# A graph network's edge ring with six slots in place of four

## The edit

`SLOTS` goes from 4 to 6, so every ring of the supertiles has six slots, three semaphores count the loads of pairs in place of two, indices are laid out five supertiles ahead in place of three, and a round of the loop has six supertiles (312 rounds in the three layers, in place of 468). The tiles `wlow`, `wpart` and `wsel`, which the prologue needs while it splits the weights, become views of `msg_all` behind the attribute buffers. SyncE reads the window bases of two supertiles ahead of each pair of loads, where it read four at each round's start.

```diff
--- before.py
+++ after.py
@@ -42,7 +42,7 @@
 PARTS = 3
 PICK = PARTS * WIN
 TERMS = 6
-SLOTS = 4
+SLOTS = 6
 AHEAD = SLOTS - 1
 PAIR = 2
 GB = 7
@@ -91,7 +91,7 @@
     SPLIT = 625 if (A * E // P) % 625 == 0 else A * E // P // 15
     SPLITS = A * E // P // SPLIT
     BLANK = BLOCKS // (SPLITS - 1)
-    assert SPLITS * SPLIT * P == A * E and SPLITS % 2 == 1 and BLANK * (SPLITS - 1) == BLOCKS and 6 * SPLIT <= SLOTS * MSG and K <= P and PICK % 32 == 0
+    assert SPLITS * SPLIT * P == A * E and SPLITS % 2 == 1 and BLANK * (SPLITS - 1) == BLOCKS and 6 * SPLIT + (6 + PARTS) * L * C <= SLOTS * MSG and K <= P and PICK % 32 == 0
 
 
     ctx = ExitStack()
@@ -130,9 +130,6 @@
         wab = sb("wab", [C, L, 2 * C])
         mask = sb("mask", [P, PARTS])
         wraw = sb("wraw", [P, L, 2 * C])
-        wlow = sb("wlow", [P, L, 2 * C])
-        wpart = sb("wpart", [P, PARTS, L, 2 * C], BF16)
-        wsel = sb("wsel", [P, 2, L, 2 * C])
         wrow = sb("wrow", [P, L, 2 * C], BF16)
         wo = sb("wo", [P, L, C])
         every = sb("every", [P, L, 4 * C + 3])
@@ -150,6 +147,10 @@
         left = [left_ring[:, k * EDGES:(k + 1) * EDGES] for k in range(SLOTS)]
         right = sb("right", [P, SLOTS, 2 * C], BF16)
 
+        late = 6 * SPLIT
+        wlow = msg_all[:, late:late + L * 2 * C].rearrange("p (l f) -> p l f", l=L)
+        wpart = msg_all[:, late + L * 2 * C:late + (2 + PARTS) * L * C].bitcast(BF16).rearrange("p (t l f) -> p t l f", t=PARTS, l=L)
+        wsel = msg_all[:, late + (2 + PARTS) * L * C:late + (6 + PARTS) * L * C].rearrange("p (u l f) -> p u l f", u=2, l=L)
         ain = msg_all[:, 0:2 * SPLIT].rearrange("p (u n) -> p u n", u=2)
         alow = msg_all[:, 2 * SPLIT:3 * SPLIT]
         apart = msg_all[:, 3 * SPLIT:6 * SPLIT].bitcast(BF16).rearrange("p (u t n) -> p u t n", u=2, t=PARTS)
@@ -508,20 +509,16 @@
                 mark(sp)
 
 
-                round_rows = []
-
                 def step(i, s, k):
                     alone = isinstance(i, int) and i == ROUNDS
                     if k % PAIR:
                         return
-                    if k == 0:
-                        _, bases = nc.values_load_multi_w_load_instructions(
-                            base_i[0:1, bass.ds(s, 1 if alone else SLOTS)], engines=[mybir.EngineType.SP],
-                            min_val=0, max_val=N - 1)
-                        round_rows[:] = [nc.s_assert_within(base + l * NPAD, 0, L * NPAD - WIN) for base in bases]
                     width = 1 if alone else PAIR
+                    _, bases = nc.values_load_multi_w_load_instructions(
+                        base_i[0:1, bass.ds(s, width)], engines=[mybir.EngineType.SP], min_val=0, max_val=N - 1)
+                    pair_rows = [nc.s_assert_within(base + l * NPAD, 0, L * NPAD - WIN) for base in bases]
                     sp.wait_ge(s_zr, freed(l, s + width - 1, SLOTS))
-                    loads(s, k, round_rows[k:k + width], s_ld[k // PAIR])
+                    loads(s, k, pair_rows, s_ld[k // PAIR])
                 supertiles(sp, [(0, step)])
 
             for u in range(2):
```

## The program it belongs to

```python
for l in range(3):
    h_in = h
    hx = h @ W_node[l]
    ef = relu(edge_attr @ W_e1[l] + b_e1[l]) @ W_e2[l] + b_e2[l]
    xi, xj = hx[dst], hx[src]
    a = sigmoid(relu(concat([xi, xj, edge_attr]) @ Wa1[l] + ba1[l]) @ Wa2[l] + ba2[l])
    msg = a * (xj + ef)
    out = layer_norm(segment_sum(msg, dst) + bias[l]) * ln_g[l] + ln_b[l]
    h = (relu(out) if l < 2 else out) + h_in
```

## The kernel as it stood

| | |
|---|---|
| time, median of 3 runs | 12111.4 us (12110.2 to 12112.32) |
| the profiled execution: time, span | 12116.45 us, 12114.5 us |
| busy: GpSimd | 9081.4 us (75%) |
| busy: TensorE, its weight loads | 5873.6 us (48%), 5266.3 us (43%) |
| busy: VectorE, ScalarE | 5145.3 us (42%), 2415.8 us (20%) |
| start of the first and the last gather | 184.3 us, 12094.0 us |
| gathers (L592): shortest, median, longest | 940, 945, 1266 ns |
| supertiles, gathers | 1875, 9375 |

### Its profile

One profiled execution on the slowest core, in us unless ns is written; L12 is line 12 of the kernel. 1 busy time (PEld: TensorE's weight loads), 2 busy tenths in 40 slices (PEclk: granted clock), 3 DMA queues, 4 the chain that ended last, 5 costly groups with the idle time before them and its releaser, 6 DMA issues.

```text
span 12114.5 us, 176636 instructions
## 1 busy us (share of the span) xinstructions
PE 5873.6 (48%) x29601; PEld 5266.3 (43%) x29602; DVE 5145.3 (42%) x15464; ACT 2415.8 (20%) x6491; POOL 9081.4 (75%) x9460
## 2 busy tenths in 40 slices
PE   4454454444444445544455445444444444444444
PEld 4444444444444444444444444444444444444444
DVE  5344444444444434444444444443444444444444
ACT  2122222222222212222222222211111111111111
POOL 5777777777777677777777777767777777777777
DMA  6233333333333233333333333323333333333332
GB/s 164 77 80 80 80 80 80 80 80 80 80 79 80 75 77 80 80 79 80 79 80 80 80 80 80 80 76 77 78 78 79 79 79 79 79 79 79 79 79 73
DMA packets 783764, 980.95 MB, mean 81 GB/s; under 512 B 464824, under 2 KB 524346, under 8 KB 783353
## 3 DMA queue, kind: packets, MB, share of 16 engines
q0 software_dynamic: 300000, 615.00, 20.8%
q1 hardware_dynamic: 374124, 323.98, 9.1%
q10 hardware_dynamic: 109611, 41.70, 1.3%
HBM read 928.45 MB, written 51.36 MB: 81 GB/s over the span
## 4 chain that ended last, share of the span: by engine, by line
POOL 44%; issue 38%; DMA 8%; PE 5%; DVE 3%; POOLq 1%; DVEq 1%; ACT 0%; SPq 0%; ACTq 0%
POOL msg_all L592 44%; DMA msg_all<-gather_table,idx 8%; PE out_ps L842 5%; DVE ahot L1099 1%; DVE hot L1078 1%; POOLq L612 0%; POOLq L319 0%; ACT idx L693 0%; SPq L443 0%; DVEq L1104 0%; POOLq L611 0%; DVE logit L1093 0%; PE zr_ps L822 0%; DVE z L1073 0%; DVEq L1078 0%
## 5 line engine op out<-in xcount | busy, mean ns | idle before, releaser
L592 POOL DMA_INDIRECT msg_all<-gather_table,idx x9375 | 9004.8, 961 | 2907.0 <-issue 2734.3
L842 PE MATMUL out_ps<-ahot,msg_all 128*128 128x32 f32 x18750 | 4386.0, 403 | 5653.7 <-DVE ahot L1099 5643.1
L842 PEld LDWEIGHTS out_ps<-ahot,msg_all 128*128 128x128 f32 x18750 | 4140.0, 329 | 6140.8 <-issue 3161.6
L1073 DVE TENSOR_TENSOR z<-zr_ps,msg_all 128x320 f32<-128x320 f32 x1875 | 921.3, 491 | 5798.2 <-DMA msg_all<-gather_table,idx 5460.2
L727 ACT ACTIVATE msg_all<-zr_ps 128x320 f32<-128x320 f32 x1875 | 819.8, 437 | 3854.2 <-PE zr_ps L835 3854.2
L835 PE MATMUL zr_ps<-right,left_ring 117*128 117x128 bf16 x9375 | 1341.7, 309 | 438.1 <-DVE left_ring L1067 436.2
L732 ACT ACTIVATE a<-logit,cur 128x5 f32<-128x5 f32 x1875 | 560.5, 299 | 4969.7 <-DVE logit L1093 4788.0
L835 PEld LDWEIGHTS zr_ps<-right,left_ring 117*128 117x128 bf16 x9375 | 1126.1, 160 | 499.5 <-issue 488.0
L1086 DVE SCALAR_TENSOR_TENSOR zw<-z,cur 128x320 f32<-128x320 f32 x1875 | 907.2, 484 | 0.0
L1093 DVE TENSOR_REDUCE logit<-zw 128x5 f32<-128x320 f32 x1875 | 893.7, 477 | 0.1
L1067 DVE TENSOR_SCALAR left_ring<-rel_ring,pidx 96x640 bf16<-96x640 int16 x1875 | 760.3, 406 | 267.8 <-issue 166.6
(11 more groups left out here) (115 smaller groups left out, 1287.6 us busy)
## 6 DMA issues: line engine op xcount, KB each, us to landing
rel_ring<-dst_minus_base SPq DMA_DIRECT2D x936, 240.0 KB
msg_all<-gather_table,idx POOLq DMA_INDIRECT x9375
right<-p_table SPq DMA_DIRECT2D x1875, 12.0 KB
left_ring<-attr_parts SPq DMA_DIRECT2D x936, 22.5 KB
left_ring<-attr_parts SPq DMA_DIRECT2D x939, 7.5 KB
left_ring<-attr_parts SPq DMA_DIRECT2D x936, 15.0 KB
gather_table<-tabs ACTq DMA_DIRECT2D x98, 128.0 KB, 1.8
p_table<-pparts ACTq DMA_DIRECT2D x98, 96.0 KB, 2.1
```

Source lines behind the costliest of these rows:

```text
L592: pool.indirect_dma_start(out=msg[k][:, j, 0:2 * C], out_offset=None, in_=table, in_offset=bass.IndirectOffsetOnAxis(ap=idx[:, at, j:j + 1 ...
L842: t = pe.matmul(out_ps[:, par, 0:WIN], msg[k][:, j, C:3 * C], ahot[:, par, j, :], start=(j == 0), stop=(j == TILES - 1))
L1073: dve.tensor_tensor(z[:, :, :], z_part(k % 2), msg[k][:, :, 0:C], ALU.add).then_inc(s_zsum, 1)
```

## A guess before measuring

The prediction took GpSimd's stream of 9375 gathers to bound the kernel, with 0 us from the deeper ring, about 0 from fewer rounds and 1 to 2 us added: 12111.4 + 1 = 12112 us, range 12092 to 12134.

## Timing with the edit

The kernel needs nearly the same time, 0.28% more.

The changed kernel takes 12144.35 us (median of 15 runs, 12141.09 to 12153.67), the kernel before 12112.15 us beside it (15 runs, 12109.75 to 12115.79): a ratio of 1.0028, 95% interval 1.002 to 1.0036. It is slower by 32 us, and outside the predicted range.

The account below looks back on a forecast made before the run.

Parts of the forecast that it names:

- a deeper ring brings nothing: GpSimd's gathers: a slot is already free before GpSimd asks for it with four slots, so 0 us expected.
- the layer borders stay: Two layer borders, 25.33 us each: the next table must be written there, and slots do not shorten that.
- the prologue costs 1 to 2 us more: Prologue: added small loads and a wider memset; GpSimd waits 42.7 us for VectorE's chain there, so delay can count.
- fewer, longer rounds cost about 0: Loop rounds fall from 468 to 312; no gap of a round's start sticks out, so about 0.
- the sum is 12111.4 + 1 us: Whole kernel: the forecast total, 12111.4 + 1 = 12112 us.
- The way to a slower kernel that it named: Gathers: new timing makes one of five 1.09 us in every supertile, ending at 12195 us; slower given 0.08.

## Looking back

### Why the prediction was wrong

The main cause of the slower time is the place of VectorE's code. More slots make the stretch of code ahead of VectorE's long loop longer, by 80 instructions as it runs (144 to 224), so the loop (12 supertiles, 309 instructions, 314 before) begins at another place in the 8 KB blocks in which code is loaded. It seems to lie across one block more there, and each of its 141 turns loads blocks again: the instruction queue's packets went from 25 to 731, and the turn, from the closing branch to the next instruction, from 0.29 to 2.89 us. In the four-slot kernel 80 instructions that stand ahead of the loop and never run set off the same loads (719 packets). VectorE comes late by that in some supertiles, its product `ahot` (the one-hot matrix times the attention) then starts 0.1 to 0.4 us into a gather 356 times in place of 59, and at the worst of these places a gather takes 1.24 us on average where most take 0.94. With VectorE's loop moved by 45 instructions that never run (called dead instructions below), the six-slot kernel took 12107.8 us where unedited it took 12160.6, beside a kernel before of 12113.8 on the same chip. With the loop so placed and a reduction added that makes VectorE 0.3 us late in 312 supertiles, it took 67 us more without the loads (12182 and 12115 us, on one other chip).

- **That a deeper ring brings nothing** because no gather waits for its slot: right. After the change the waits for the message sum fell from 106.6 to 1.8 us, and the gathers' idle time stayed at 2907 us. With the loads in each turn gone, six slots took between 0.9988 and 1.0011 of the kernel before, in four comparisons.
- **That the layer borders stay** at 25.3 us each: right.
- **That the prologue costs 1 to 2 us more**: not seen. GpSimd waited 45.0 us for VectorE in place of 42.7, but the first gather started at 183.8 in place of 184.3 us.
- **That fewer, longer rounds cost about 0**, since no gap on GpSimd sticks out at a round's start: this step failed. It looked for the cost of a round on GpSimd alone, as gaps. The longer rounds moved VectorE's code, the turn of VectorE's loop became 2.6 us longer, and that came back to GpSimd as longer gathers (38.0 us), without one new gap.
- **That the sum is 12111.4 + 1 us**: it left out the term that moved. The mean gather went from 960.5 to 964.6 ns; times 9375 that is 38 us, nearly the whole growth of the span in the two traces (38.4).
- **The way to a slower kernel that it named**, one gather in five made longer by new timing (12195 us, chance 0.08): the right place, but priced for every supertile and held unlikely, with no cause named that would move the timing. The lateness came in a few supertiles of each twelve: of the 49.5 us of gather time between the unedited kernel and the one with 45 dead instructions, 41 lie in three of the twelve.

The Trainium skill, page "Runtime: NRT & Kernel Launch", section "Instruction fetch mechanics", says that a taken branch to a target outside the window of instructions held on the engine forces a load before execution goes on. The turn of 2.89 us with a load at the branch agrees. It gives the blocks as 16 KB; here the loads are 8 KB, some 128 instructions apart, and the measurement decides.

What stays open: kernels that load nothing in their turns still differ, by 17 us on one chip (8 and 45 dead instructions: 12132 and 12115 us) and by 20 us on another (24 and 45: 12127 and 12108 us). In the traces of the last two most of it lies in one supertile of each twelve, whose five gathers together are 162 ns over five times 940 ns in the slower kernel and 61 ns in the faster (101 ns x 141 turns = 14 us, of 15.7 us between the two gather times). In that supertile the compare that makes `left_ring` starts 0.10 to 0.26 us ahead of a gather in 124 of the 141 turns of the slower kernel and in 8 of the faster, and with 8 dead instructions in 102. So the traces show the same kind of thing, VectorE's operations at a bad moment of a gather; why these kernels meet it differently is not shown, and no run tried it. Nor was it tested whether the gather waits for the port that it shares with VectorE; the runs show that the lateness of VectorE is enough to lengthen it.

### What to carry to other kernels

When a ring or a round changes its length, look at the code it generates as well as at the waits: count the instructions of the longest loop on each engine, and compare the packets of the instruction queue and the turn of each loop before and after. Some dead instructions ahead of the loop test this cheaply, since they move the code and nothing else (here a move changed the time by up to 20 us even between kernels without the loads, so try several lengths). And where one engine sets the pace without ever waiting, ask how long its instructions take and what runs beside the long ones: here the loss was not a gap but 4 ns on each of 9375 gathers.

### What the runs showed of the hardware

- A loop of 309 instructions on VectorE either loaded nothing or five blocks of 8 KB in each turn, depending on where it began; 8 instructions in front of it that never run decided (41 packets in place of 731).
- The load at the branch cost 2.6 us a turn on VectorE, which has slack; GpSimd paid 0.2 to 0.4 us a turn for it, in gathers (33 to 53 us over 141 turns, against 24 and 45 dead instructions). With 100 dead instructions (734 packets) and in the four-slot kernel with 80 (719) the same loads cost 25 to 45 us and 12 us; why less is not shown.
- The length of a gather goes with the moment at which `ahot` starts in it: 950 ns at 0 to 0.1 us, 1236 at 0.3 to 0.4 us, and 954 again at 0.4 to 0.5 us, in the kernel before. Where `ahot` starts in the 0.26 us ahead of it, it takes 1028 ns on average, and 944 where no VectorE operation overlaps it.
- Loads of instructions that go on during a gather do not lengthen it by themselves: 944.0 ns with one, 944.1 without, where no VectorE operation overlaps it, in the changed kernel.
- The unedited kernel before took 12112, 12131 and 12114 us in the three comparisons, the middle one on a chip known to be another than the last; differences of this size are read within one chip only.
